# Moving the clearing of two stacks off GpSimd, splitting the first weight tensor and dropping filler matmuls in a transformer block

### Which function is being tuned?

```python
mod = (silu(c) @ wmod).reshape(8, 6, 1, 128)
sa, ca, ga, sb, cb, gb = (mod[:, i] for i in range(6))
ga, gb = (sign(g) * max(|g|, 0.25) for g in (ga, gb))      # sign(0) = 1
h = layernorm(x) * (1 + ca) + sa
q, k, v = h @ Wq + bq, h @ Wk + bk, h @ Wv                 # 16 heads of 8
att = softmax(causal(q k^T / sqrt(8)))
y = (att @ v) @ Wo + bo
x = x + ga * (layernorm(y) * gamma + beta)
h = layernorm(x) * (1 + cb) + sb
x = x + gb * (shared_ffn(h) + top-2 of 8 experts(h))
```

### What was edited?

- GpSimd no longer clears `q_stack` (128 x 4096 float32 words). Instead ScalarE writes zeros to partitions 64 to 127 of `q_stack` in four pieces and DVE writes the bfloat16 value -1 to partitions 64 to 127 of `k_stack` in four pieces (before, the two shared the zeros of `k_stack`, two pieces each). The stack transfers that fill rows 0 to 71 now wait for all eight pieces. The small `minus_one` input, its transfer and the wait for it are gone.
- The first weight tensor `early` has two of its four modulation blocks (322.5 KB become 200 KB, with a padding of 11 words per partition); the other two move to `late`, and `mods.1` waits for `late`. `early` is issued by ScalarE's queue ahead of its first instruction, instead of third on SyncE's.
- On DVE, spreading the condition (`silu_rep`, 128x128) comes after `h1T.1` instead of ahead of the normalisation.
- The ten `fill` matmuls among `s1.2` to `s1.10` are dropped.

```diff
@@ ORDER
-    "pe": ("warm.10 mods.0 xt warm.2 k q k0 q0 mods.1 gates s1.0 s1.1 s1.2 fill.1 s1.3 fill.2 s1.4 fill.1 s1.5 fill.1 s1.6"
-           " fill.1 max.0.0 s1.7 fill.3 v s1.8 s1.9 fill.1 s1.10 s2.0 s2.1 s1.11 s2.2 s1.12 s1.13 s1.14 s1.15 max.1.0 s1.16"
+    "pe": ("warm.10 mods.0 xt warm.2 k q k0 q0 mods.1 gates s1.0 s1.1 s1.2 s1.3 s1.4 s1.5 s1.6"
+           " max.0.0 s1.7 v s1.8 s1.9 s1.10 s2.0 s2.1 s1.11 s2.2 s1.12 s1.13 s1.14 s1.15 max.1.0 s1.16"
...
-    "dve": ("zeros.0 zeros.1 xstat cond xn mods.0 h1T.1 krest qrest k0 qlow mods.1 s1.0 s1.1 s1.2 s1.3 s1.4 s1.5 gates s1.6"
+    "dve": ("zeros.0 zeros.1 zeros.2 xstat zeros.3 cond xn mods.0 h1T.1 rep krest qrest k0 qlow mods.1 s1.0 s1.1 s1.2 s1.3"
...
-    "act": ("zeros.2 zeros.3 cond h1T.0 khi qhi kmid qmid q0 gates max.0.0 v s2.0 s2.1 s2.2 max.1.0 max.2.0 s2.3 s2.4 s2.5"
+    "act": ("zeros.0 zeros.1 zeros.2 zeros.3 cond h1T.0 khi qhi kmid qmid q0 gates max.0.0 v s2.0 s2.1 s2.2 max.1.0 max.2.0"
...
-    "pool": ("prepare xstd.0 xstd.1 zeros klow msplit.0.0 rows residual v wd msplit.1.0 sel.0 sel.1 msplit.2.0 msplit.3.0"
+    "pool": ("prepare xstd.0 xstd.1 klow msplit.0.0 rows residual v wd msplit.1.0 sel.0 sel.1 msplit.2.0 msplit.3.0"
@@ sync
-            sp.dma_start(early_sb[:, :], early).then_inc(early_in, 16)
             sp.dma_start(qkv_sb[:, :], qkv).then_inc(qkv_in, 16)
...
-            sp.wait_ge(zeros_ready, G + 1)
-            sp.dma_start(k_stack[MAX_AT:P, :, :].rearrange("p h t -> p (h t)").bitcast(F32), minus_one).then_inc(minus_in, 16)
...
             def stack(g):
 
+                sp.wait_ge(zeros_ready, 2 * G)
@@ gpsimd
-            def zeros():
-
-                nc.gpsimd.memset(q_stack[:, :, :].rearrange("p h t -> p (h t)").bitcast(F32), 0.0).then_inc(zeros_ready, 1)
@@ scalar
+            act.dma_start(early_sb[:, :], early).then_inc(early_in, 16)
...
-                dst = k_stack[P // 2:P, GH * g:GH * (g + 1), :].rearrange("p h t -> p (h t)").bitcast(F32)
+                dst = q_stack[P // 2:P, GH * g:GH * (g + 1), :].rearrange("p h t -> p (h t)").bitcast(F32)
@@ vector
+            def spread_condition():
+
                 dve.wait_ge(cond_step, 2)
                 nc.vector.tensor_scalar(silu_rep[:, :], silu_c2[:, :].to_broadcast([P, P]), 0.5, None, ALU.mult).then_inc(cond_ready, 1)
...
-                nc.vector.memset(k_stack[P // 2:P, GH * g:GH * (g + 1), :].rearrange("p h t -> p (h t)").bitcast(F32), 0.0).then_inc(zeros_ready, 1)
+                nc.vector.memset(k_stack[P // 2:P, GH * g:GH * (g + 1), :].rearrange("p h t -> p (h t)").bitcast(F32), MINUS_ONES).then_inc(zeros_ready, 1)
@@ tensor, modulation(i)
                 if i == 0:
+                    pe.wait_ge(early_in, 16)
                     pe.wait_ge(cond_step, 2)
                 else:
                     pe.wait_ge(mods_ready, i)
+                    pe.wait_ge(late_in, 16)
...
-                if n == 0:
-                    pe.wait_ge(minus_in, 16)
@@ tables
-EARLY = {"cond": 1, "bq": 1, "bk": 1, "bq0": 1, "bk0": 1, "ident": P, "mod": 4 * C}
+EARLY = {"cond": 1, "bq": 1, "bk": 1, "bq0": 1, "bk0": 1, "pad": 11, "ident": P, "mod": 2 * C}
```

More of the change, by code:

```diff
@@ L52 @@
 MASKED = -3.0e38
+MINUS_ONES = -(1.0 + 0xBF80 / 2.0 ** 23)
 UNITS_F32 = 8
@@ L138, with block_kernel @@
 MISC_USES = [s for s in steps("pe") if s[0] in ("xt", "max", "o", "ot", "x2t")]
-def block_kernel(nc, x, early, qkv, late, ffn, minus_one, out):
+def block_kernel(nc, x, early, qkv, late, ffn, out):
     q_scr = nc.dram_tensor("q_scr", [PARTS, P, T], BF16, kind="Internal").ap()
@@ L181, in block_kernel @@
         wq, wk, wv, wq0, wk0 = (field(qkv_sb, QKV, n) for n in ("wq", "wk", "wv", "wq0", "wk0"))
-        gate_w, wo, w_router, gamma, beta, bo, bv, after = (
-            field(late_sb, LATE, n) for n in ("gate", "wo", "router", "gamma", "beta", "bo", "bv", "after"))
+        gate_w, mod_w2, wo, w_router, gamma, beta, bo, bv, after = (
+            field(late_sb, LATE, n) for n in ("gate", "mod2", "wo", "router", "gamma", "beta", "bo", "bv", "after"))
         ident_bf, causal, pick = (field(late_sb, LATE, n).bitcast(BF16) for n in ("ident_bf", "causal", "pick"))
@@ L231, in block_kernel @@
         x_half_in = [sem(f"x_half_in{i}") for i in range(HALVES)]
-        early_in, qkv_in, late_in, ffn_in, minus_in = (sem(n) for n in ("early_in", "qkv_in", "late_in", "ffn_in", "minus_in"))
+        early_in, qkv_in, late_in, ffn_in = (sem(n) for n in ("early_in", "qkv_in", "late_in", "ffn_in"))
         warm_ready, zeros_ready, row_step, row_ready, v_step, v_ready = (
@@ L460, in _ @@
                    "v": values, "klow": lambda: low("k", k_rest, k_parts),
-                   "prepare": prepare, "zeros": zeros, "residual": residual, "wd": gated_down, "rows": gate_rows, "centre": centre, "gamma": with_gamma,
+                   "prepare": prepare, "residual": residual, "wd": gated_down, "rows": gate_rows, "centre": centre, "gamma": with_gamma,
                    "bias": split_bias, "msplit": split_max, "sel": select}
@@ L752, in finish @@
                                         ALU.add).then_inc(out_ready, 1)
-            run = {"xstat": x_stat, "cond": condition, "mods": modulation, "xn": x_normal, "h1T": modulate, "k0": project_k0,
+            run = {"xstat": x_stat, "cond": condition, "rep": spread_condition, "mods": modulation, "xn": x_normal, "h1T": modulate, "k0": project_k0,
                    "krest": lambda: rest_of("k", k_bank, bk, k_parts, k_rest), "qrest": lambda: rest_of("q", q_bank, bq, q_parts, q_rest),
@@ L793, in modulation @@
                     pe.wait_ge(mods_ready, i)
+                    pe.wait_ge(late_in, 16)
                 for j in (2 * i, 2 * i + 1):
-                    inst = nc.tensor.matmul(mod_bank[:, j:j + 1], mod_w[:, C * j:C * (j + 1)], silu_c2[:, :], start=True, stop=True)
+                    w = (mod_w, mod_w2)[i][:, C * (j % 2):C * (j % 2 + 1)]
+                    inst = nc.tensor.matmul(mod_bank[:, j:j + 1], w, silu_c2[:, :], start=True, stop=True)
                 inst.then_inc(mods_made, 1)
@@ L1002, in _ @@
                 run[name](*numbers)
-EARLY = {"cond": 1, "bq": 1, "bk": 1, "bq0": 1, "bk0": 1, "ident": P, "mod": 4 * C}
+EARLY = {"cond": 1, "bq": 1, "bk": 1, "bq0": 1, "bk0": 1, "pad": 11, "ident": P, "mod": 2 * C}
 QKV = {"wk0": C, "wq0": C, "wk": C, "wq": C, "wv": C}
-LATE = {"ident_bf": P // 2, "causal": P // 2, "after": PARTS - 1, "bv": C, "gate": 2 * C, "wo": C, "router": E, "gamma": C, "beta": C, "bo": C,
+LATE = {"ident_bf": P // 2, "causal": P // 2, "after": PARTS - 1, "bv": C, "gate": 2 * C, "mod2": 2 * C, "wo": C, "router": E, "gamma": C, "beta": C, "bo": C,
         "pick": FB * P // 2}
@@ L1050 @@
         "cond": a["L0_c"][core], "bq": bq[by_dim], "bk": bk[by_dim], "bq0": first_heads(bq[None, :]), "bk0": first_heads(bk[None, :]),
-        "ident": np.eye(P, dtype=np.float32), "mod": mod[:, [0, 1, 3, 4], :]}) for core in range(CORES)]
+        "pad": np.zeros((P, 11), np.float32), "ident": np.eye(P, dtype=np.float32), "mod": mod[:, [0, 1], :]}) for core in range(CORES)]
     qkv = packed(QKV, {"wk0": first_heads(wk), "wq0": first_heads(wq), "wk": wk[:, by_dim], "wq": wq[:, by_dim], "wv": a["L0_attn_Wv"]})
@@ L1055 @@
         "after": (np.arange(P)[:, None] > np.arange(PARTS - 1)[None, :]).astype(np.float32), "bv": rows(a["L0_attn_bv"]),
-        "gate": mod[:, [2, 5], :], "wo": a["L0_attn_Wo"], "router": a["L0_ffn_router"], "gamma": rows(a["L0_attn_gamma"]),
+        "gate": mod[:, [2, 5], :], "mod2": mod[:, [3, 4], :], "wo": a["L0_attn_Wo"], "router": a["L0_ffn_router"], "gamma": rows(a["L0_attn_gamma"]),
         "beta": rows(a["L0_attn_beta"]), "bo": rows(a["L0_attn_bo"]), "pick": bf16_bits(pick.reshape(P, FB * P))})
@@ L1065 @@
                        "down": np.ascontiguousarray(down.reshape(MB, P, C).transpose(1, 0, 2))})
-    minus_one = bf16_bits(np.full((PARTS, H * T), -1.0))
     nc = bacc.Bacc("TRN2", target_bir_lowering=False, num_devices=CORES)
@@ L1073 @@
     block_kernel(nc, given("x", (T, C)), given("early", early[0].shape), given("qkv", qkv.shape), given("late", late.shape),
-                 given("ffn", ffn.shape), given("minus_one", minus_one.shape), nc.dram_tensor("out_x", (T, C), F32, kind="ExternalOutput").ap())
-    per_core = [{"x": np.ascontiguousarray(a["L0_attn_x"][core]), "early": early[core], "qkv": qkv, "late": late, "ffn": ffn,
-                 "minus_one": minus_one} for core in range(CORES)]
+                 given("ffn", ffn.shape), nc.dram_tensor("out_x", (T, C), F32, kind="ExternalOutput").ap())
+    per_core = [{"x": np.ascontiguousarray(a["L0_attn_x"][core]), "early": early[core], "qkv": qkv, "late": late, "ffn": ffn} for core in range(CORES)]
     r = run_bass_kernel_spmd(nc, per_core, core_ids=list(range(CORES)))
```

### Where does the old version spend its time?

How to read it: one execution, slowest core, us unless ns; L and a number is a source line. 1 busy time by engine, 2 the same in 40 slices (tenths; PEclk the granted TensorE clock), 3 DMA queues, 4 the chain that set the end, 5 groups by cost and what they waited for, 6 DMA issues and landing times.

```text
span 98.5 us, 1779 instructions; the slowest of 8 cores (95.5 to 98.5 us)
## 1 busy us (share of the span) xinstructions
PE 86.5 (88%) x573; PEld 47.2 (48%) x573; DVE 63.4 (64%) x245; ACT 40.5 (41%) x90; POOL 35.4 (36%) x66
## 2 busy tenths in 40 slices
PE   5914599899999988679999999999999999999970
PEld 2203334733225752333455444445448694697760
DVE  5637725793542399999999984000836858978860
ACT  6600207600010252072978884896843432224300
POOL 6939300401071295017478889335220032000000
PEclk9996559995555589999999999999999999999999
DMA  2899902842671673000000000000000000000201
GB/s 52 117 267 282 336 6 78 266 85 47 176 226 32 191 201 93 3 1 2 4 8 5 0 5 1 7 3 3 0 7 0 0 0 0 0 0 0 60 0 53
DMA packets 3711, 6.45 MB, mean 65 GB/s; under 512 B 563, under 2 KB 2611, under 8 KB 3699
## 3 DMA queue, kind: packets, MB, share of 16 engines
q1 hardware_dynamic: 3702, 6.33, 23.7%
HBM read 4.97 MB, written 1.31 MB: 64 GB/s over the span
## 4 chain that ended last, share of the span: by engine, by line
PE 67%; DVE 18%; DMA 6%; ACT 3%; issue 2%; SPq 1%; DVEq 0%
PE s_bank L848 14%; PE pv_bank L889 10%; DVE s_bank L660 10%; PE s_bank L866 10%; PE s_bank L953 8%; DMA early_sb<-early 6%; PE s_bank L780 4%; PE s_bank L990 3%; PE s_bank L812 3%; DVE silu_rep L600 3%; PE pv_bank L786 2%; PE pv_bank L925 2%; DVE row_max L660 2%; PE pv_bank L816 2%; PE misc L902 2%
## 5 line engine op out<-in xcount | busy, mean ns | idle before, releaser
L660 DVE CUSTOM_DVE_ANT_0 s_bank<-s_bank,causal_row 128x128 f32<-128x128 f32 (+3 forms) x64 | 29.1, 528 | 8.5 <-PE s_bank L848 8.5
L515 ACT ACTIVATE probs<-s_bank 128x512 f32<-128x512 f32 x40 | 22.1, 594 | 7.0 <-PE s_bank L866 6.5
L848 PE MATMUL s_bank<-k_stack,q_stack 125*128 125x512 bf16 (+3 forms) x52 | 13.4, 328 | 2.1 <-DVE row_max L660 1.9
L866 PE MATMUL s_bank<-q_stack,k_stack 128*128 128x256 bf16 (+1 forms) x96 | 14.9, 260 | 0.3 <-ACT probs L515 0.3
L889 PE MATMUL pv_bank<-probs,v_aug 128*32 128x256 f32 (+1 forms) x192 | 12.8, 353 | 0.0
L452 POOL TENSOR_SCALAR_AFFINE_SELECT probs<-probs 128x512 f32<-128x512 f32 x15 | 9.4, 634 | 6.2 <-ACT probs L515 6.2
L866 PEld LDWEIGHTS s_bank<-q_stack,k_stack 128*128 128x128 bf16 x96 | 7.1, 99 | 7.6 <-issue 6.1
L953 PE MATMUL s_bank<-h2T,ffn_sb 128*128 128x256 f32 x40 | 10.1, 386 | 0.0
L660 DVE DVE_READ_ACCUMULATOR2_ANT row_max<- 128x1 f32 x64 | 9.1, 143 | 0.0
L848 PE MATMUL s_bank<-k,q 32*128 32x128 f32 (+2 forms) x24 | 8.8, 539 | 0.4 <-ACT q L487 0.3
L511 ACT ACTIVATE max_rows<-misc 24x128 bf16<-24x128 bf16 x8 | 2.1, 262 | 15.8 <-PE misc L897 15.8
(11 more groups left out here) (127 smaller groups left out, 120.5 us busy)
## 6 DMA issues: line engine op xcount, KB each, us to landing
k_stack<-k_scr SPq DMA_DIRECT2D x4, 288.0 KB
q_stack<-q_scr SPq DMA_DIRECT2D x4, 288.0 KB
ffn_sb<-ffn SPq DMA_DIRECT2D x1, 960.0 KB, 10.0
late_sb<-late SPq DMA_DIRECT2D x1, 645.0 KB, 8.1
k_scr<-k_parts SPq DMA_DIRECT2D x2, 256.0 KB, 3.1
q_scr<-q_parts SPq DMA_DIRECT2D x3, 128.0 KB, 2.7
early_sb<-early SPq DMA_DIRECT2D x1, 322.5 KB, 6.0
qkv_sb<-qkv SPq DMA_DIRECT2D x1, 320.0 KB, 6.5
```

The costliest lines, as they stand in the source:

```text
L515: nc.scalar.activation(probs[:, 512 * n:512 * (n + 1)], s2_bank[n % S2_BANKS][:, :], ACT.Exp, scale=SCALE).then_inc(exp_done, 1)
L660: inst = nc.vector.tensor_tensor_reduce(out=src, in0=src, in1=causal_row[:, T - w:T], scale=1.0, scalar=MASKED, op0=ALU.add, op1=ALU.max, ...
L848: inst = nc.tensor.matmul(dst[:, at:at + w], q, k, start=True, stop=True)
L866: inst = nc.tensor.matmul(dst[:, at:at + P * nq], k_stack[:, hh, P * kt:P * (kt + 1)], q_stack[:, hh, P * qt:P * (qt + nq)], start=not mas ...
```

### What were the times without the change?

| what | value |
|---|---|
| time, median of 3 runs | 99.93 us (99.69 to 100.13) |
| span of the profiled execution (slowest core, 5) | 98.5 us |
| spans of the 8 cores | 95.5 to 98.5 us |
| busy PE / DVE / ACT / POOL | 86.5 / 63.4 / 40.5 / 35.4 us |
| chain of waits, whole span | PE 67%, DVE 18%, DMA 6%, ACT 3% |
| in the chain of waits: transposes of x start / projections start | 11.01 / 13.01 us |
| in the chain: `s1.3` / `v` / `s1.8` start | 20.51 / 31.55 / 33.25 us |
| in the chain, 20.5 to 33.7 us: fillers (L780) | 0.59, 3 x 0.54, 1.39 us |
| first stack transfer issued (L326) | 21.58 us |
| granted TensorE clock, 16 to 20 us / 20 to 24 / 24 to 32 / 36 to 40 | 1.00 / 0.72 / 0.50 / 1.00 |

### What was predicted before the run?

The prediction took the kernel as one serial run into the DVE-bound reductions: 2.5 us from the front plus 3.6 us of fillers minus 0.8 us gave 5.3 us, so 99.93 becomes 94.6 us, range 92.9 to 96.9 us.

### What happened to the run time?

Faster: a run takes 2.9% less time than it did.

The kernel became faster: 97.5 us median of 4 runs (96.53 to 98.12) against 100.03 us (99.69 to 100.36) of the kernel before beside it. The ratio is 0.9714, with a 95% interval of 0.9643 to 0.9785. The forecast was 94.6 us, in a range from 92.9 to 96.9 us; the time lies above it, and the gain is about half of the 5.3 us that were forecast. (One of the four runs fell in a slower state of the chip and is left out of the ratio, not of the median.)

The account below looks back on a forecast made before the run.

Parts of the forecast that it names:

- DVE was held by GpSimd's clearing: Front: DVE's work ends with GpSimd's clearing of q_stack; without it projections start near 10.5 us, 2.5 us gained.
- the fillers did not hold the clock: Score part: clock was 0.50 from 24 to 32 us despite fillers, so scores without them should keep 1.57 us each.
- the forecast 27.1 us: Score part: PE would be ready for the stacked scores at 33.25 - 2.5 - 3.6 = 27.1 us.
- the landing of the stacks: Stack transfers before the stacked scores: the next limit, moving until some 8 us after issue; 2.5 us earlier is about 27.3 us.
- the fillers' 3.6 us: Score part: fillers of 0.59, 3 x 0.54 and 1.39 us in PE's chain, 3.6 us in all, counted as gained.
- 0.5 us for the row maxima behind the stacks: Score part: the row maxima, queued behind the stacks, may cost half a microsecond.
- the clock staying low past the scores: After the scores: without fillers clock stays 0.50, PE's 12 us at half speed gives 100.5 us; chance of slower 0.04.

### Why the forecast of the time was too low

**The main cause of the measured outcome.** The kernel is 2.9% faster because GpSimd no longer clears the query stack while DVE prepares the front: with that clearing alone put back into the changed kernel it took 100.31 us, as before the change, against 97.5 us. (Taking only the clearing out of the kernel before was not run.) Beside the clearing, four DVE instructions that normalise x took 3.59 us (3.25 in the kernel before) and without it 1.11 us. That brings the projections 1.95 us and the first transfer that fills the stacks 1.92 us forward, averaged over the eight cores. From there the gain is passed on by a transfer that fills the stack of the second head group: its landing starts the first score from the stacks, and every core ends 65.3 to 65.7 us after that score, before and after the change. The average start of that score moved from 31.65 to 28.99 us; the rest beyond the 1.92 us goes, by the traces, to three cores whose TensorE had been later than the transfer, and to a landing that was 0.3 us shorter. Taking the fillers out adds little: alone it is worth 0.4% (ratio 0.9958, 0.9918 to 0.9998), and with the fillers put back the changed kernel took 98.21 us instead of 97.5, two measurements whose ranges of the ratio overlap. The other edits of the front gave nothing while the clearing was there: with it put back and all of them in place, the projections started 0.67 us later than in the kernel before. What they give without it was not run by itself. In the changed kernel the last of DVE's own clearings, 0.91 us, stands in every core's chain ahead of the first use of the weights, which makes it the next thing to try.

**Right, the size a little high: DVE was held by GpSimd's clearing, worth about 2.5 us.** The forecast read this from DVE ending its work with the clearing on one core. It measured 2.16 us between the slowest cores (projections at 10.85 instead of 13.01 us), 1.95 us on average. The other cores of the kernel before bear the reading out: the clearing ran 3.51 us on each, the spreading of the condition over 128x128 took anything from 2.26 to 3.45 us, and on all eight it ended 0.07 to 0.09 us behind the clearing. The Trainium skill, page "SBUF — State Buffer", section "Who interferes with whom", says that the port pair which VectorE and GpSimd share is the only place where engines contend for SBUF, and that it is an exclusive lock. The trace agrees: with the clearing put back and running from 7.63 to 11.14 us on the slowest core, the first two pieces of DVE's normalisation, begun at 8.20 us, were done only at 11.30 us. Not every DVE instruction was held: one on two 128x1 operands took its usual 0.16 us at 8.12 us, amid the clearing.

**Right on the slowest core, not on all: the fillers did not hold the clock.** On the slowest cores it was 0.50 between 24 and 28 us with and without fillers, and two score matmuls of 384 columns took 1.64 us in both. But without fillers it fell between 19 and 21 us on all eight cores, and with them, put back into the changed kernel, only at 23 us on four of them. PE was done with all work ahead of the stacked scores at 25.94 us, even earlier than the forecast 27.1 us.

**The step that failed: the landing of the stacks.** The forecast gave the transfers "some 8 us" after the first issue, set the landing at 27.3 us, 0.2 us behind TensorE, and so counted nearly all of the fillers' 3.6 us as gained. It landed at 29.82 us on the slowest core, 10.4 us after the first issue, and 9.3 to 10.4 us after it on all cores. The 8 us were read from the byte rates of core 5, the slowest and the only one on the profile page, in slices of 2.46 us. Three things were missing in them. On that same core the last bytes moved 8.6 to 8.9 us after the issue. A transfer has landed only some time after its last bytes: 0.3 to 0.7 us in a run that held the later transfers back, so that the gap could be read. And core 5 had issued the later transfers behind the landing, where after the change they are in flight before it, which costs about 0.55 us. By these figures an estimate is 9.4 to 10.2 us; the measured average is 9.9 us. (The forecast's own terms do not quite meet either: 8 us behind an issue 2.5 us earlier is 27.1 us, and 0.2 and 0.5 us make 0.7, not 0.8.) Five of the eight cores of the kernel before already stood waiting for this transfer, 9.9 to 10.6 us after its first issue. So of the 3.6 us of fillers in core 5's path, nothing was on the path of those five. With the fillers alone taken out of the kernel before it took 99.6 us against 99.81 us, a ratio of 0.9958 (0.9918 to 0.9998); with them put back into the changed kernel 98.21 us against 97.5. The forecast's sum was 2.5 + 3.6 - 0.8 us; measured were 2.2 us at the front and 0.9 us for the rest: 3.1 us between the spans (98.5 and 95.4 us).

**Did not show: 0.5 us for the row maxima behind the stacks.** From the first stacked score to the end it is 65.45 us before and 65.44 us after on the slowest cores.

**Did not happen: the clock staying low past the scores.** It was back at 1.00 by 33 to 35 us on all cores after the change, by 34 to 36 us before it, while DVE was the limit.

**What sets the landing.** That the landing is the limit is shown: with half of the bytes read back (the scores of half of the heads left out) it came 8.3 us after the first issue instead of 9.9, every core still ended 65.4 to 65.7 us after its first stacked score, and the time fell to 95.14 us. What makes up the 9.9 us is shown in part. The transfers of the two later groups in flight cost about 0.55 us of it: with those held back it was 9.35 us (and the kernel slower, 99.91 us, as the later groups then came too late). Half the bytes in as many packets (3705 in both profiles) are worth 1.6 us. The Trainium skill, page "Perfetto Trace Analysis", section "DMA Optimizations", says that small DMAs, below 2 KB, have a significant overhead per transfer, and that batching them into 4 or 8 KB can raise the rate much. The runs here fit it, with rows of 4 and 2 KB inside a transfer: half as many bytes in each row took away only 1.6 of 9.9 us. No run joined rows to more than 4 KB. The time from the last bytes to the landing is 0.3 to 0.7 us. How the rest divides between four issues in a row (3.5 us from the first issue at 19.38 to the end of the fourth), the time to the first bytes and the cost of a row was not separated.

### What carries over to other kernels?

Look at every core before a sum is made, and at those that end earlier above all: the slowest core's chain shows the limit of an unlucky core, and the others may already stand at the next limit, which caps what removing the first can give. A transfer's time to land is to be taken from a core that waited for it, from issue to the end of the wait, and not from byte rates: the last bytes move 0.3 to 0.7 us before the landing, and coarse slices hide their tail. When a chain runs through a fixed tail, find the event from which the tail is constant (here 65.3 to 65.7 us on 8 cores in six of seven kernels); then a change is worth what it moves that event, and nothing else.

### What did the runs show of the hardware?

- A clearing on GpSimd (128 x 4096 words, 3.51 us) stretched four DVE instructions from 1.11 to 3.59 us and a fifth (128x128) from 0.22 to 2.57 us. On all eight cores the fifth ended 0.07 to 0.09 us behind the clearing, whenever it had begun.
- Four transfers of 288 KB issued within 3.5 us landed 9.3 to 10.4 us after the first issue; with 144 KB each, 7.5 to 8.6 us.
- With the later transfers held back, SyncE's wait for these transfers ended 0.3 to 0.7 us after their last bytes.
- The granted clock fell to 0.50 while PE was fully busy with float32 matmuls on 32 partitions, with fillers among them (from 21 to 25 us by core before the change, from 19 to 23 us with them put back) and without (from 19 to 21 us after the change).
- The granted clock of the records and the durations can disagree. The weight loads of core 4 after the change, in the timeline:

```profile
11.79 0.34 PEld L815 LDWEIGHTS s_bank<-h1T,qkv_sb 128*128 128x128 f32 x1 [0.52 <-issue]
12.64 0.34 PEld L815 LDWEIGHTS s_bank<-h1T,qkv_sb 128*128 128x128 f32 x1 [0.52 <-issue]
13.40 0.19 PEld L815 LDWEIGHTS s_bank<-h1T,qkv_sb 128*128 128x128 f32 x1 [0.43 <-issue]
13.83 0.19 PEld L815 LDWEIGHTS s_bank<-h1T,qkv_sb 128*128 128x128 f32 x1 [0.24 <-issue]
```

  Between 8 and 20 us the records of core 4 after the change grant 1.00 throughout, yet its first projections ran no faster than before, where 0.50 is granted from 9 to 14 us: the loads stand 0.85 us apart up to 12.64 us and 0.43 us apart from 13.40 us on. By the records the projections had the full clock, by the durations only their second half had it.
